# Preparing a later stage's weights inside an earlier stage

**Profiler page.** How to read it: one execution, slowest core, us unless ns; L and a number is a source line. 1 busy time by engine, 2 the same in 40 slices (tenths; PEclk the granted TensorE clock), 3 DMA queues, 4 the chain that set the end, 5 groups by cost and what they waited for, 6 DMA issues and landing times. The chain is left out here.

```text
span 3979.8 us, 63042 instructions
## 1 busy us (share of the span) xinstructions
PE 3589.2 (90%) x15663; PEld 2279.0 (57%) x15663; DVE 3291.3 (83%) x4513; ACT 2107.7 (53%) x4289; POOL 2323.3 (58%) x2852
## 2 busy tenths in 40 slices
PE   6748999999999999549999999999999999998598
PEld 5645656556556555325555555555555555665486
DVE  6754767777677677579999999999999999997697
ACT  2204666667666666444455554554544545444464
POOL 6602332332333323158888888888888888765563
PEclk9969999999999999779999999999999999999799
DMA  4510333433433334430011110111111011101784
GB/s 139 159 55 28 74 88 65 80 81 66 82 78 75 86 65 81 79 106 24 24 45 32 32 42 19 45 32 42 32 34 40 21 42 42 21 0 21 240 288 159
DMA packets 651718, 275.04 MB, mean 69 GB/s; under 512 B 549089, under 2 KB 589682, under 8 KB 651634
## 3 DMA queue, kind: packets, MB, share of 16 engines
q1 hardware_dynamic: 638834, 253.17, 25.1%
q10 hardware_dynamic: 8704, 16.78, 1.5%
q0 software_dynamic: 4096, 4.20, 0.7%
HBM read 137.75 MB, written 136.32 MB: 69 GB/s over the span
## 5 line engine op out<-in xcount | busy, mean ns | idle before, releaser
L1300 ACT ACTIVATE scan_S<-scan_S,scan_alpha 128x256 f32<-128x256 f32 x2048 | 789.9, 448 | 865.1 <-DVE scan_Sq L1367 594.9
L1223 POOL TENSOR_TENSOR scan_uk<-scan_u,scan_qk 128x512 f32<-128x512 f32 x1024 | 1105.6, 1101 | 84.6 <-POOL scan_u L1213 79.5
L1477 PE MATMUL scan_S<-scan_uk,scan_ident 128*128 128x512 f32 x2048 | 1027.7, 617 | 92.7 <-POOL scan_uk L1223 57.4
L1489 PE MATMUL scan_p_o<-scan_Sq,scan_ident 128*128 128x256 f32 x4096 | 969.5, 380 | 0.0
L1489 PEld LDWEIGHTS scan_p_o<-scan_Sq,scan_ident 128*128 128x128 f32 x4096 | 780.7, 191 | 324.4 <-issue 244.0
L1357 DVE TENSOR_TENSOR scan_Sk<-scan_S,scan_qk 128x1024 f32<-128x1024 f32 x512 | 626.2, 1223 | 34.1 <-PE scan_S L1477 26.3
L1361 DVE TENSOR_REDUCE scan_r<-scan_Sk 128x64 f32<-128x1024 f32 x512 | 627.0, 1225 | 17.6
L1477 PEld LDWEIGHTS scan_S<-scan_uk,scan_ident 128*128 128x128 f32 x2048 | 344.9, 189 | 512.1 <-POOL scan_uk L1223 406.0
L1367 DVE TENSOR_TENSOR scan_Sq<-scan_S,scan_qk 128x1024 f32<-128x1024 f32 x512 | 621.7, 1214 | 2.0 <-PE scan_S L1477 2.0
L938 PE MATMUL lay_p_y<-lay_w,lay_hid 128*128 128x256 f32 x2048 | 457.2, 381 | 33.0 <-ACT lay_hid L843 33.0
L938 PEld LDWEIGHTS lay_p_y<-lay_w,lay_hid 128*128 128x128 f32 x2048 | 384.1, 190 | 98.3 <-issue 45.9
(11 more groups left out here) (213 smaller groups left out, 4434.0 us busy)
## 6 DMA issues: line engine op xcount, KB each, us to landing
scratch_qkv<-lay_conv_out SPq DMA_DIRECT2D x384, 128.0 KB, 3.4
scan_qk<-scratch_qkv SPq DMA_DIRECT2D x128, 256.0 KB, 2.8
scratch_residual<-emb_x SPq DMA_DIRECT2D x64, 256.0 KB, 2.3
lay_res<-scratch_residual ACTq DMA_DIRECT2D x32, 512.0 KB, 4.0
scratch_hidden<-lay_h SPq DMA_DIRECT2D x32, 512.0 KB, 3.8
scratch_gate<-lay_gate SPq DMA_DIRECT2D x32, 512.0 KB, 4.6
scan_v<-scratch_qkv SPq DMA_DIRECT2D x64, 256.0 KB, 3.8
scratch_o<-scan_o SPq DMA_DIRECT2D x64, 256.0 KB, 4.6
```

Source lines behind the costliest of these rows:

```text
L1223: nc.gpsimd.tensor_tensor(uk[x][:, gs], us, over_d(1, slot, at, t), ALU.mult).then_inc(uk_ready[x], 1)
L1300: last = nc.scalar.activation(S[x][:, g], S[x][:, g], ACT.Copy, scale=alpha[:, x * GC + g, bass.ds(n, 1)])
L1477: last = nc.tensor.matmul(S[x][:, bank * 2:bank * 2 + 2].rearrange("p g e d -> p (g e d)"), ident[:], uk[x][:, bank * 2:bank * 2 + 2].rear ...
L1489: last = nc.tensor.matmul(p_o[slot][:, 0:2 * G * DH], ident[:], Sq[:, slot, e].rearrange("p t g d -> p (t g d)"), start=(e == 0), stop=(e ...
```

**Old kernel.**

| what | value |
|---|---|
| time, median of 3 runs | 3974.92 us (3974.18 to 3976.89) |
| the profiled execution's own time | 3981.82 us |
| its span in the profile | 3979.8 us |
| mean granted TensorE clock | 0.969 |
| PE / DVE / ACT / POOL busy, share of the span | 90% / 83% / 53% / 58% |

**Reference program.**

```python
real = freq_real_w[tokens]; imag = freq_imag_w[tokens]          # embedding: gather, scale, rotate
...
x = freq_feat @ fte_w + fte_b
x = x * jnp.cos(pp) + jnp.roll(x, 1, axis=-1) * jnp.sin(pp)
residual = x
x_ft = jnp.fft.rfft(xb, axis=2, norm='ortho')                   # low modes mixed, shrunk, back
...
x = x + residual
x = layernorm(x, ln1_g, ln1_b)
h = jax.nn.gelu(x @ mlp_w1 + mlp_b1, approximate=False)
x = x + h @ mlp_w2 + mlp_b2
x = layernorm(x, ln2_g, ln2_b)
...
q = jax.nn.silu(_short_conv_1d(x @ Wq + bq, q_conv))            # k, v alike
alpha = jax.nn.sigmoid(x @ Wa + ba); beta = jax.nn.sigmoid(x @ Wb + bb)
out_gate = jax.nn.silu(x @ Wg + bg)
```

**Change tried.** The buffers of the halves and of what leads to them move into a class `Halves` that lives across the first three stages. The raw weights are loaded during the embedding into `mixed_sb`, the buffer that `mix_modes` writes later. The steps of the preparation are laid between the items of the embedding: `turns` gets a `head` of unrolled turns and calls `between(k)` after each of them. DVE keeps the four min/max reductions and the two subtractions; the scaling by row and the high halves are done by ACT; PE's bias matmuls are spread over eight turns. In `layers` the loads are down from ten to six. Three of them (`ident`, `idft`, `half`) are waited for at the start, `rows` and `bab` where they are first read, and `w2` before the MLP's second product.

```diff
-def turns(eng, stages, items, unroll=SLOTS):
-    most = max(lag for _, lag in stages)
+def turns(eng, stages, items, unroll=SLOTS, head=0, between=None):
...
     for k in range(most):
         turn(k, k)
+        if between is not None:
+            between(k)
     if rounds > 0:
...
+class Halves:
+    def __init__(self, s, mixed_sb, dims):
+        D, H, NH, H2 = dims["D"], dims["H"], dims["NH"], dims["D"] // P
+        HK, NW = H // P, 4 * H2 * D + H2 * 2 * NH
+        self.w1 = s.sb("w1", [P, 2, H2, H], FP16)
+        self.wp = s.sb("wp", [P, 2, NW], FP16)
+        self.cols = s.sb("cols", [P, HK + 6 * H2 + 3 * H2 * dims["KC"]])
+        self.bias_up = s.sb("bias_up", [P, HK])
+        self.scale_cols = s.sb("scale_cols", [P, 4, 2])
+        self.maxes, self.mins = s.sb("maxes", [P, 2]), s.sb("mins", [P, 2])
+        self.all_max, self.diag, self.ones = s.sb("all_max", [2, 1]), s.sb("diag", [2, 2]), s.sb("ones", [2, P])
+        whole = mixed_sb[:].rearrange("p h b r m -> p (h b r m)")
+        self.w1_whole = whole[:, 0:H2 * H].rearrange("p (c n) -> p c n", c=H2)
+        self.w1_scaled = whole[:, H2 * H:2 * H2 * H]
+        self.wp_whole = whole[:, 2 * H2 * H:2 * H2 * H + NW]
...
+                sp.dma_start(cols[:], d["cols"]).then_inc(weights_loaded, 16)
+                sp.dma_start(w1_whole, d["w1"].rearrange("(c p) n -> p c n", p=P)).then_inc(weights_loaded, 16)
+                sp.dma_start(wp_whole[:, 0:4 * H2 * D].rearrange("p (k c n) -> p k c n", k=4, c=H2),
+                             d["wp"].rearrange("k (c p) n -> p k c n", p=P)).then_inc(weights_loaded, 16)
+                sp.dma_start(wp_whole[:, 4 * H2 * D:NW].rearrange("p (c n) -> p c n", c=H2),
+                             d["wab"].rearrange("(c p) n -> p c n", p=P)).then_inc(weights_loaded, 16)
...
+                prepared = Steps(dve, w_step)
+                def take_max(n, op, to, w):
+                    nc.vector.tensor_reduce(to[:, n:n + 1], w, AX.X, op)
+                def prepare(k):
+                    if k == 6:
+                        dve.wait_ge(weights_loaded, 4 * 16)
+                        dve.wait_ge(w1_by_row, 1)
+                        take_max(0, ALU.min, halves.mins, w1_scaled)
+                    elif k == 9:
+                        take_max(0, ALU.max, halves.maxes, w1_scaled)
+                    elif k == 12:
+                        take_max(1, ALU.min, halves.mins, wp_whole)
+                    elif k == 15:
+                        prepared(nc.vector.tensor_reduce(halves.maxes[:, 1:2], wp_whole, AX.X, ALU.max))
+                        prepared(nc.vector.tensor_scalar(halves.mins[:], halves.mins[:], -1.0, None, ALU.mult))
+                        nc.vector.tensor_tensor(halves.maxes[:], halves.maxes[:], halves.mins[:], ALU.max).then_inc(max_taken, 1)
+                    elif k == 18:
+                        dve.wait_ge(max_turned, 1)
+                        prepared(nc.vector.tensor_reduce(halves.all_max[:], p_max[0:2, 0:P], AX.X, ALU.max))
+                        nc.vector.tensor_scalar(halves.diag[:], ident[0:2, 0:2], halves.all_max[:], None, ALU.mult).then_inc(diag_ready, 1)
+                    elif k == 21:
+                        dve.wait_ge(max_spread, 1)
+                        prepared(nc.vector.tensor_scalar(scale_cols[:, 0], p_max[:, P:P + 2], 1e-30, None, ALU.max))
+                        prepared(nc.vector.reciprocal(scale_cols[:, 1], scale_cols[:, 0]))
+                        prepared(nc.vector.tensor_scalar(scale_cols[:, 2], scale_cols[:, 1], WEIGHT_MAX, None, ALU.mult))
+                        nc.vector.tensor_scalar(scale_cols[:, 3], scale_cols[:, 0], 1.0 / (WEIGHT_MAX * ROW_SCALE), None, ALU.mult)\
+                            .then_inc(scales_known, 1)
+                        dve.wait_ge(bias_done, 1)
+                        nc.vector.tensor_tensor(halves.bias_up[:], p_bias[:, 0:HK], cols[:, 0:HK], ALU.add).then_inc(halves_ready, 1)
+                    elif k == 27:
+                        dve.wait_ge(w_high, 1)
+                        low = halves.w1[:, 1].rearrange("p c n -> p (c n)")
+                        nc.vector.scalar_tensor_tensor(out=low, in0=w1_scaled, scalar=scale_cols[:, 2, 0:1],
+                                                       in1=halves.w1[:, 0].rearrange("p c n -> p (c n)"), op0=ALU.mult, op1=ALU.subtract)\
+                            .then_inc(halves_ready, 1)
+                    elif k == 31:
+                        dve.wait_ge(w_high, 2)
+                        nc.vector.scalar_tensor_tensor(out=halves.wp[:, 1], in0=wp_whole, scalar=scale_cols[:, 2, 1:2],
+                                                       in1=halves.wp[:, 0], op0=ALU.mult, op1=ALU.subtract).then_inc(halves_ready, 1)
+                turns(dve, [(place, 0)], B, FLY, head=32, between=prepare)
+                dve.wait_ge(halves_ready, 3)
...
+                def prepare(k):
+                    if k == 3:
+                        act.wait_ge(weights_loaded, 4 * 16)
+                        for c in range(H2):
+                            by_row = w1_scaled.rearrange("p (c n) -> p c n", c=H2)[:, c]
+                            last = nc.scalar.activation(by_row, w1_whole[:, c], ACT.Copy, scale=cols[:, b_norm + c:b_norm + c + 1])
+                        last.then_inc(w1_by_row, 1)
+                    elif k == 24:
+                        act.wait_ge(scales_known, 1)
+                        nc.scalar.activation(halves.w1[:, 0].rearrange("p c n -> p (c n)"), w1_scaled, ACT.Copy, scale=scale_cols[:, 2, 0:1])\
+                            .then_inc(w_high, 1)
+                    elif k == 28:
+                        nc.scalar.activation(halves.wp[:, 0], wp_whole, ACT.Copy, scale=scale_cols[:, 2, 1:2]).then_inc(w_high, 1)
+                turns(act, [(copy_rows, 0), (copy_modes, 2)], B, FLY, head=30, between=prepare)
...
+                def prepare(k):
+                    if 4 <= k < 4 + HK:
+                        n = k - 4
+                        if n == 0:
+                            pe.wait_ge(weights_loaded, 4 * 16)
+                        for c in range(H2):
+                            last = nc.tensor.matmul(p_bias[:, n:n + 1], w1_whole[:, c, n * P:(n + 1) * P],
+                                                    cols[:, b_norm + H2 + c:b_norm + H2 + c + 1], start=(c == 0), stop=(c == H2 - 1))
+                        if n == HK - 1:
+                            last.then_inc(bias_done, 1)
+                    elif k == 17:
+                        pe.wait_ge(max_taken, 1)
+                        nc.tensor.transpose(p_max[0:2, 0:P], halves.maxes[:], ident[:]).then_inc(max_turned, 1)
+                    elif k == 20:
+                        pe.wait_ge(diag_ready, 1)
+                        nc.tensor.matmul(p_max[:, P:P + 2], halves.ones[:], halves.diag[:], start=True, stop=True).then_inc(max_spread, 1)
+                turns(pe, [(turn_rows, 0), (project, 1), (transform, 2)], B, FLY, head=22, between=prepare)
...
-        n_loads = 10
+        rows_loaded, w2_loaded = s.sem("rows_loaded"), s.sem("w2_loaded")
+        n_loads = 3
...
-                sp.dma_start(rows[:], d["rows"]).then_inc(loaded, 16)
-                sp.dma_start(cols[:], d["cols"]).then_inc(loaded, 16)
-                sp.dma_start(bab[:], d["bab"]).then_inc(loaded, 16)
                 sp.dma_start(half[:], d["half"][:, 0:NT]).then_inc(loaded, 16)
-                sp.dma_start(w1_whole, d["w1"].rearrange("(c p) n -> p c n", p=P)).then_inc(loaded, 16)
-                sp.dma_start(w2[:], d["w2"].rearrange("(c p) n -> p c n", p=P)).then_inc(loaded, 16)
-                sp.dma_start(wp_whole[:, 0:4 * H2 * D].rearrange("p (k c n) -> p k c n", k=4, c=H2),
-                             d["wp"].rearrange("k (c p) n -> p k c n", p=P)).then_inc(loaded, 16)
-                sp.dma_start(wp_whole[:, 4 * H2 * D:NW].rearrange("p (c n) -> p c n", c=H2),
-                             d["wab"].rearrange("(c p) n -> p c n", p=P)).then_inc(loaded, 16)
+                sp.dma_start(rows[:], d["rows"]).then_inc(rows_loaded, 16)
+                sp.dma_start(bab[:], d["bab"]).then_inc(rows_loaded, 16)
+                sp.dma_start(w2[:], d["w2"].rearrange("(c p) n -> p c n", p=P)).then_inc(w2_loaded, 16)
...
+                    pool.wait_ge(rows_loaded, 32)
...
-                nc.vector.tensor_copy(ident16[:], ident[:])
-                step = Steps(dve, w_step)
-                w1_by_row = w1_scaled.rearrange("p (c n) -> p c n", c=H2)
-                for c in range(H2):
-                    step(nc.vector.tensor_scalar(w1_by_row[:, c], w1_whole[:, c], cols[:, b_norm + c:b_norm + c + 1], None, ALU.mult))
-                for n, w in enumerate((w1_scaled, wp_whole)):
-                    nc.vector.tensor_reduce(mins[:, n:n + 1], w, AX.X, ALU.min)
-                    step(nc.vector.tensor_reduce(maxes[:, n:n + 1], w, AX.X, ALU.max))
```

(86 more changed lines are left out.)

1 line of the change is left out of this document (removed).

**Estimate beforehand.** The prediction took POOL's gathers to pace the embedding and a wait for three small loads to remain in the seam before the layers. Sum: 3974.9 - 36 - 1 + 4 + 1, about 3943 us; range 3933 to 3956 us.

**Outcome.** The kernel now needs 0.84% less time.

| | before | after |
|---|---|---|
| time, median | 3975.9 us (3971.49 to 3979.73, 6 runs) | 3944.12 us (3937.65 to 3946.19, 6 runs) |
| ratio of the two | | 0.9916, 95% interval 0.9904 to 0.9929 |
| the profiled execution's own time | 3981.82 us | 3945.26 us |
| span in the profile | 3979.8 us | 3943.1 us |
| granted TensorE clock | 0.969 | 0.973 |

A forecast was written before the change was run, and what follows sets the result against it.

The forecast's parts named there:

- Loads and preparation both leave the path (36 us): Seam before the layers: 16 us of ten loads and 24 us of DVE's preparation go; PE starts near 245, gaining 36 us.
- The residual's earlier load gives up to 1 us on top: DVE's first addition in the layers: ACT issues the residual's load about 40 us earlier, gaining up to 1 us more.
- The embedding pays 4 us: Embedding: most added work is absorbed; 4 us lost where PE is still catching up with the gathers.
- the first lumps on DVE: Embedding: first of DVE's added passes, in lumps every three turns or more; with the bias matmuls they lose 4 us.
- Added waits in the layers' loop cost 1 us: Layers' loop: added waits were put at 1 us lost.
- The slower outcome, in which the embedding pays 45 us,: Embedding: gathers and PE stall with every lump, added work comes in series; kernel 3983 us; chance of over 0.2% slower 0.03.
- the 16 us that DVE got to do: Embedding: six DVE passes of about 2.3 us each and small steps, some 16 us of added work.
- DVE's 43 us of idle time: Embedding: DVE's idle time, with four items in flight, absorbs most of the added work.

**Why the prediction was right.**

The forecast was 3943 us and the kernel took 3944.12 us, 31.8 us less than before. **The main cause** is the one that was named: the start of the layers no longer waits for the loading and splitting of the weights. From the layers' first load to DVE's first addition there passed 44.06 us before and 9.42 us after, 34.6 us less. The embedding, which does that work now, became 6.2 us longer, and at the scan's first load the kernel is 28.9 us ahead. That the sum came out so near is in part luck. Up to there the forecast had 32 us; what was missing came from the scan, which the forecast did not have and which lost two stops of DVE of 3.5 us each. And the timed runs of either kernel spread over 8 us, so that no agreement to 1 us can be read from their medians.

- *Loads and preparation both leave the path (36 us): right, 34.2 us at PE's start.* With the ten loads put back on one semaphore and the preparation left in the embedding, PE started 15.64 us after the first load, against 40.27 us before and 6.1 us in the changed kernel: 24.6 us are the preparation's and 9.5 us the loads'. The 2 us short of the forecast are the residual's doing: its 512 KB, issued beside the three small loads, delay them. With that load held back DVE started 3.45 us after the first load instead of 5.39 us, and PE 4.16 us after it instead of 6.1 us.
- *The residual's earlier load gives up to 1 us on top: right in sign, 0.5 us.* From PE's first transposes to the first addition it is 3.32 us instead of 3.79 us. Held back, the residual made the addition 0.65 us later.
- *The embedding pays 4 us, since the first lumps on DVE and the bias products fall where PE is still catching up with the gathers: too small (6.2 us), and wrong in its cause.* POOL waited 8.1 us for PE in its gathers, no more than the 9.0 us before. Without the two later subtractions alone the layers' first load came at 241.06 us, without any of the arithmetic at 240.36 us (246.71 us with all of it, 240.55 us before). The 0.7 us between the first two are all that shows of the four reductions and the bias products, and two profiles of the kernel before differ by 1.3 us. What costs are the two subtractions, and mostly because POOL stands still beside them: an index copy took 1.42 us and a gather 2.76 us; with reductions of the same length at the same places they took 0.20 and 0.94 us. POOL's last gather started at 190.00 us before and at 194.41 us after; with those reductions it started at 191.16 us, with no pass there at 189.96 us. So the hold-up of POOL is about half of the 6.2 us (3.25 us), and some 1.2 us came with the reductions too, from a cause that stays open. The other 1.75 us arose behind the last gather: the mean granted clock was 0.86 from 195 to 207 us against 1.00 in the same part of before (190 to 202 us), so that part of it ran at the lower of the two levels, 1.2 GHz, and eight matmuls of the last items took 1.86 us instead of 1.03 us. PE had waited 1.87 us for a gather just ahead of that, but it had waited 1.84 us at the same place of before, where the clock did not fall. In the second profile of the kernel before it fell too, but only over the last item (eight matmuls in 1.82 us). With the two subtractions left out it stayed at 1.00 there (190 to 202 us), and from the last gather to the layers' first load it took 51.10 us. Why it fell stays open.
- *Added waits in the layers' loop cost 1 us: they cost nothing.* From the first addition to the scan's first load the two profiles differ by 0.4 us, in favour of the change.
- *The slower outcome, in which the embedding pays 45 us,* needed PE and the gathers to stall with every lump on DVE. The embedding paid 6.2 us for the 16 us that DVE got to do, and POOL's waits for PE did not grow; that DVE's 43 us of idle time and the four items in flight took up the rest fits this and was not tested.
- *What was left out: a stage whose code does not change can still run differently.* In both profiles of the kernel before DVE stops twice in the scan for 3.5 us with no releaser; in the six profiles of kernels with the change it never does. In the 7 us around the first stop the instruction queue moved four packets, and none in the like stretch (2420 to 2427 us) of the changed kernel; over the whole scan it moved 34 in both profiles of the kernel before and 24 in all six of kernels with the change. The stops are gone also where the preparation's arithmetic was left out and only the early loads and the unrolled turns stayed, so the arithmetic is not what removed them. That the stops are waits for instructions, moved by the other length of DVE's code ahead of the scan, fits this, but was only argued: no run isolated it. The Trainium skill's "Runtime: NRT & Kernel Launch", section "Instruction fetch mechanics", says that a taken branch to code outside the window of blocks at hand forces a fetch by DMA before the engine goes on; the packets beside the stops agree with that.

On the hold-up of POOL, the Trainium skill's "SBUF — State Buffer", section "Who interferes with whom", says that a DVE instruction with two SBUF inputs contends with a GpSimd instruction that reads SBUF, and that a reduction does not. The trace agrees: 1.42 us against 0.20 us for the copy, 2.76 us against 0.94 us for the gather. It also shows an exception: a gather that started 0.06 us after the first subtraction took its usual 0.95 us.

**What to carry to other kernels.**

When a stage begins with weights that every engine waits for, read the seam from its first load to the first real work, and see which earlier stage has slack on the engines that the preparation needs and a buffer that it does not write yet; here 34.6 us came off the seam for 6.2 us in the embedding. Of the work that is laid beside an engine that sets the pace, ask not only how long it is but what it holds: a pass with one operand in SBUF held up neither a gather nor a copy of POOL, and one with two, as long, held up both. In such a seam, give each load its own wait at its first reader, and count what a large load on another queue does to the small ones in front of it.

**What the runs showed of the hardware that was not expected.**

- A DVE pass with two SBUF operands (2.4 us) stretched POOL's index copy from 0.20 to 1.42 us and an indirect DMA's issue from 0.94 to 2.76 us; a reduction of 2.3 us at the same place stretched neither.
- A load of 512 KB issued from ACT's queue beside three small ones on SP's delayed the last of the three by 1.5 to 1.9 us (4.92 to 5.39 against 3.45 us from the first issue to the reader's start), though that one carries 2 KB.
- DVE stopped for 3.5 us at two fixed places of the scan's loop, with instruction packets moving, in both profiles of one kernel; with other code ahead of the loop the stops were gone, 7.0 us in all.
